# Where the next batch's capped attention runs: beside the experts, or beside the two uncapped attentions

### What is the reference?

```python
x = norm(x + L0_attn(x)); x = norm(x + L0_ffn(x))   # L0_attn: 16 heads of 16, capped: 50 * tanh(s / 50)
x = norm(x + L1_attn(x)); x = norm(x + L1_ffn(x))   # scan mixer; gated feed-forward
x = norm(x + L2_attn(x)); x = norm(x + L2_ffn(x))   # retention; L2_ffn is attention, 16 heads of 16, uncapped
x = norm(x + L3_attn(x)); x = norm(x + L3_ffn(x))   # 8 heads of 32 with one key head, uncapped; 8 experts, top 2, and a shared one
```

### Which lines change?

Front moves. In the three batches of the loop it now runs beside a2, a3, their projections and their closings, which have become one stage without barriers, written as generators (Resident, KeyAttention, TurnedClose, KeyNorm, put together by Rear); the experts run alone. The fourth batch keeps the old functions. In the joint stage there are 3 score banks and an output bank for the rear, 3 banks for Front, and one bank, kept by a Turner, through which the transposes of both programs go (the closings' second transposes use the output bank). Both programs now work on pieces of 4 blocks of 128 x 128 scores, where they had 8. The casts of queries and keys, which ScalarE made in a2 and a3, are made by GpSimd in the joint stage. The experts' first weights are loaded at the start of their stage, and no longer during a3's projection.

```diff
+class Turner:
+    def __init__(self, bank):
+        self.bank, self.released = bank, None
+    def claim(self, pe):
+        if self.released:
+            pe.wait_ge(*self.released)
+    def until(self, sem, n):
+        self.released = sem, n
...
 class CappedAttention:
...
-                if x[1] >= 3:
-                    pe.wait_ge(self.y_done, x[1] - 2)
...
+            self.turner.claim(pe)
...
             last.then_inc(self.turned, 1)
+            self.turner.until(self.untangled, i + 1)
...
 class Front:
...
-                                         lambda g: pace(33.0 + 2.7 * g))
+                                         turner, blocks, lambda g: pace(33.0 + 216.0 / 16 / self.attention_steps * g))
...
+class KeyAttention:
+    ROWS, BLOCKS, NS, NPB, AHEAD, INFLIGHT = 96, 4, 9, 6, 3, 4
+    GROUPS = {1: (-1, (6, 7, 8)), 4: (0, (0, 1, 2)), 7: (0, (3, 4, 5))}
+    CHUNKS_AT = (2, 1, 1, 2, 1, 1, 2, 1, 1)
...
+        for n in range(NH + 1):
+            for s in range(NS):
...
+                yield self.step(n, s)
+                if n < NH:
+                    scores(n, s)
+                    for i in self.chunks_of(n, s):
+                        maxima(n + 2, i)
+                if s in self.GROUPS:
+                    d, segs = self.GROUPS[s]
+                    if 0 <= n + d < NH:
+                        weigh(n + d, segs)
+                if s == 1 and n + 1 < NH:
+                    turn_maxima(n + 1)
+                if s == 2 and n + self.AHEAD < NH:
+                    turn_part(n + self.AHEAD, 0)
+                if s == 3 and n:
+                    turn_out(n - 1)
+                if s == 5 and n + self.AHEAD < NH:
+                    turn_part(n + self.AHEAD, 1)
...
+class Rear:
...
+        ring = [c.enter_context(psum(nc, f"{name}_ring{i}", [P, CH], F32)) for i in range(3)]
+        O = c.enter_context(psum(nc, f"{name}_o", [P, CH], F32))
...
+            a2 = KeyAttention(nc, early, core, name + "_a2", [(p2.moved[0], NT)], [(p2.moved[1], NT)], QK, V, Y,
+                              consts, ring, O, turner, Pb, Vh, at((-12, 17.0), (0, 40.0), (144, 193.0), (148, 197.0)), D=16,
+                              NH=16, k0=256, kper=True, scale=0.25)
...
+        a3 = KeyAttention(nc, c, core, name + "_a3", [(n3.normed, 2), (n3.p_normed, 1)], [(p3.moved[0], NT)], QK, V, Y,
+                          consts, ring, O, turner, Pb, None, at((-12, 241.0), (0, 260.0), (72, 386.0), (76, 391.0)), D=32, NH=8, k0=256,
+                          kper=False, scale=1.0 / 16.0)
...
 def batch(nc, whole, b, more, x_loaded, dram, out, W, WH, X, XT, Y0, ident, negq, negk, ones, BIAS, diag, NA, e50,
...
+        if more:
...
+                ahead = Front(nc, c, core, "next", raw, low, (xt_sent, 16), both("w0qkv"), Y0, (ident, identf, negk),
+                              e50, ROPE[0], stamps((0.0, 0.0), (33.0, 30.0), (256.0, 402.0)), turner, 4)
+                behind = Rear(nc, c, core, "rear", X, XT, W, spare, YT, Vh, wa, (wa_sent, 32), both("w3"), (ident, identf, negq),
+                              ROPE[1], eps, turner, lambda s: s)
+                with nc.Block() as block:
+                    @block.tensor
+                    def _(pe):
+                        weave(behind.tensor(pe), ahead.tensor(pe))
...
-                    @block.tensor
-                    def _(pe):
-                        weave(moe.tensor(pe), ahead.tensor(pe))
...
+                    if more:
+                        for p in range(2):
+                            ring.load_up(sp, p)
+                            ring.load_down(sp, p)
+                    weave(moe.sync(sp))
```

More of the change, by code:

```diff
@@ L1050, in __init__ @@
         self.RC = sb("RC", [P, self.NSL, self.NG])
[L1051 to L1055, removed]
+        self.Pb = [sb(f"P{i}", [P, blocks * P]) for i in range(self.NPB)]
+        self.Sp = [x[:, 0:blocks * P] for x in banks[0:2]]
+        self.TP = turner.bank[:, :].bitcast(BF16)
+        self.TO = turner.bank[:, 0:self.NSL * P]
+        self.O = banks[2]
         self.cast, self.q_stacked, self.k_stacked, self.pool_link = S("cast"), S("q_stacked"), S("k_stacked"), S("pool")
@@ L1281, in tensor @@
                     turn(*after[-1])
[L1282 to L1285, removed]
+                d, segs = self.groups.get(s, (0, ()))
+                if 0 <= n + d < NH:
+                    for x in segs:
+                        weigh(n + d, x)
                 if s == 3 and n:
-                    if after:
-                        pe.wait_ge(self.untangled, after[-1][1] + 1)
                     turn_out(n - 1)
@@ L1313, with __init__ @@
 class Front:
-    def __init__(self, nc, c, core, name, raw, low, raw_loaded, W, Y, consts, e50, rope, pace):
+    def __init__(self, nc, c, core, name, raw, low, raw_loaded, W, Y, consts, e50, rope, pace, turner, blocks):
         sb = lambda n, shape, dt=F32: c.enter_context(sbuf(nc, f"{name}_{n}", shape, dt))
-        banks = [c.enter_context(psum(nc, f"{name}_bank{i}", [P, CH * n], F32)) for i, n in enumerate((2, 2, 1, 1))]
+        banks = [c.enter_context(psum(nc, f"{name}_bank{i}", [P, n], F32)) for i, n in enumerate((blocks * P, blocks * P, CH))]
+        self.attention_steps = -(-NT * (NT + 1) // 2 // blocks)
         QK, V = sb("qk", [P, NT, 320]), sb("v", [P, NT, 64])
@@ L1530, in _, with __init__, bank, tensor @@
                     start_loads(sp, loads)
+class Resident:
+    def __init__(self, nc, core, name, XT, W, ready, banks, moves, when, squares=None):
+        S = lambda n: core.sem(f"{name}_{n}")
+        self.nc, self.XT, self.W, self.ready, self.banks, self.moves, self.when, self.squares = (
+            nc, XT, W, ready, banks, moves, when, squares)
+        cols = W[0].shape[2]
+        self.parts = [(a, min(a + 512, cols)) for a in range(0, cols, 512)]
+        self.made = [S(f"made{i}") for i in range(len(self.parts))]
+        self.moved = [S(f"moved{i}") for i in range(len(self.parts))]
+        self.DEEP = len(banks) // len(self.parts)
+    def bank(self, t, i):
+        return self.banks[(t * len(self.parts) + i) % len(self.banks)]
+    def tensor(self, pe):
+        for t in range(NT):
+            yield self.when(t)
+            if t == 0:
+                for w in self.ready:
+                    pe.wait_ge(*w)
+            for i, (a, e) in enumerate(self.parts):
+                if t >= self.DEEP:
+                    pe.wait_ge(self.moved[i], t - self.DEEP + 1)
+                mms = [m for k in range(KC) for m in pairs([x[:, k, t * P:(t + 1) * P] for x in self.XT],
+                                                           [w[:, k, a:e] for w in self.W])]
+                for j, (x, w) in enumerate(mms):
+                    last = self.nc.tensor.matmul(self.bank(t, i)[:, 0:e - a], x, w, start=(j == 0),
+                                                 stop=(j == len(mms) - 1))
+                last.then_inc(self.made[i], 1)
+    def scalar(self, act):
+        nc = self.nc
+        for t in range(NT):
+            yield self.when(t)
+            act.wait_ge(self.made[0], t + 1)
+            src = self.bank(t, 0)
+            if self.squares is not None:
+                nc.scalar.activation(self.squares[:, t, :], src[:, 0:self.squares.shape[2]], ACT.Square)
+            for j, (dst, u, v) in enumerate(self.moves[0]):
+                last = nc.scalar.activation(dst[:, t, :], src[:, u:v], ACT.Copy)
+            last.then_inc(self.moved[0], 1)
+    def vector(self, dve):
+        if len(self.parts) == 1:
+            return
+        for t in range(NT):
+            yield self.when(t)
+            dve.wait_ge(self.made[1], t + 1)
+            (dst, u, v), = self.moves[1]
+            self.nc.vector.tensor_copy(dst[:, t, :], self.bank(t, 1)[:, u:v]).then_inc(self.moved[1], 1)
@@ new lines, with __init__, sums, wide @@
+class TurnedClose:
+    PAIRS = NT // 2
+    def __init__(self, nc, c, core, name, X, XT, Y, YT, places, ready, W, identf, eps, banks, bank, turner, when):
+        S = lambda n: core.sem(f"{name}_{n}")
+        self.nc, self.X, self.XT, self.Y, self.YT, self.ready, self.W = nc, X, XT, Y, YT, ready, W
+        self.identf, self.eps, self.banks, self.bank, self.turner, self.when = identf, eps, banks, bank, turner, when
+        self.at = {t: s * (max(g for _, g in places.values()) + 1) + g for t, (s, g) in places.items()}
+        self.y_turned, self.y_taken, self.made, self.var_done, self.root, self.scaled = (
+            S("y_turned"), S("y_taken"), S("made"), S("var"), S("root"), S("scaled"))
+        self.normed, self.turned, self.high_taken, self.taken, self.link = (
+            S("normed"), S("turned"), S("high_taken"), S("taken"), S("v"))
+        sb = lambda n, shape: c.enter_context(sbuf(nc, f"{name}_{n}", shape, F32))
+        self.ST, self.MV, self.RS, self.NM = sb("st", [P, NT, 6]), sb("mv", [P, NT, 2]), sb("rs", [P, NT]), sb("nm", [P, NT])
+    def sums(self, t):
```

(161 more changed lines are left out.)

550 lines of the change are left out of this document (490 added, 60 removed).

### Where does the old version spend its time?

One profiled execution on the slowest core, in us unless ns is written; L12 is line 12 of the kernel. 1 busy time (PEld: TensorE's weight loads), 2 busy tenths in 40 slices (PEclk: granted clock), 3 DMA queues, 4 the chain that ended last, 5 costly groups with the idle time before them and its releaser, 6 DMA issues. The chain is left out here.

```text
span 4251.8 us, 80658 instructions
## 1 busy us (share of the span) xinstructions
PE 3450.7 (81%) x30440; PEld 2509.3 (59%) x30546; DVE 2382.5 (56%) x5530; ACT 1960.0 (46%) x3124; POOL 957.8 (23%) x1688
## 2 busy tenths in 40 slices
PE   0678978697997887869898798887889879786998
PEld 0455755475765565547666575564666557555676
DVE  5326558565444566755554545866454364585656
ACT  1684236443665334634367423553446643264431
POOL 2300114223220203321321011323132102143212
PEclk9898989798998798969899889897999879798899
DMA  8001000100211100010120100001012110001012
GB/s 306 12 21 60 6 1 1 53 2 31 76 33 41 60 6 1 1 52 2 53 71 29 63 26 6 2 13 41 1 68 66 46 60 6 1 2 43 1 53 95
DMA packets 52147, 160.29 MB, mean 38 GB/s; under 512 B 7718, under 2 KB 9128, under 8 KB 47176
## 3 DMA queue, kind: packets, MB, share of 16 engines
q1 hardware_dynamic: 51784, 155.41, 10.2%
HBM read 132.71 MB, written 22.68 MB: 37 GB/s over the span
## 5 line engine op out<-in xcount | busy, mean ns | idle before, releaser
L759 DVE TENSOR_REDUCE a_MX<-a_S 128x1 f32<-128x512 f32 (+2 forms) x864 | 445.8, 551 | 79.5 <-PE a_S L576 61.1
L703 ACT ACTIVATE a_P<-a_S 128x1024 f32<-128x1024 f32 (+1 forms) x360 | 333.8, 939 | 301.5 <-PE a_S L549 301.4
L572 PE MATMUL a_S<-a_KT,a_QT 96*128 96x512 bf16 (+2 forms) x864 | 303.0, 362 | 65.4 <-DVE a_MX L759 55.6
L1303 ACT ACTIVATE next_a_P<-next_bank 128x1024 f32<-128x1024 f32 (+1 forms) x240 | 225.3, 939 | 237.8 <-PE next_bank L1231 196.9
L549 PE MATMUL a_S<-a_QT,a_KT 99*128 99x128 bf16 (+6 forms) x1680 | 291.8, 281 | 3.8 <-ACT a_P L703 2.6
L2653 POOL TENSOR_TENSOR h_hl<-h_g,h_hh 128x512 fp32r<-128x512 f32 (+1 forms) x102 | 131.0, 1285 | 453.3 <-DVE h_hh L119 453.3
L1310 ACT ACTIVATE next_a_P<-next_a_P 128x1024 f32<-128x1024 f32 (+1 forms) x240 | 231.4, 966 | 0.0
L612 PE MATMUL a_O<-a_P,a_Vh 128*32 128x128 f32 (+1 forms) x5184 | 225.2, 276 | 3.6 <-POOL a_P L313 1.2
L313 POOL TENSOR_SCALAR_AFFINE_SELECT a_P<-a_P 128x128 f32<-128x128 f32 (+2 forms) x360 | 126.4, 363 | 377.5 <-ACT a_P L703 357.1
L612 PEld LDWEIGHTS a_O<-a_P,a_Vh 128*32 128x32 f32 (+1 forms) x5184 | 182.0, 118 | 24.0 <-issue 11.4
L1255 PE MATMUL next_bank<-next_a_P,next_a_Vh 128*32 128x128 f32 x3456 | 152.0, 292 | 54.2 <-ACT next_a_P L1310 38.2
(11 more groups left out here) (1145 smaller groups left out, 10002.4 us busy)
## 6 DMA issues: line engine op xcount, KB each, us to landing
h_shares<-gates SPq DMA_DIRECT2D x48, 256.0 KB, 4.4
f3uph<-cut_wup_h SPq DMA_DIRECT2D x12, 768.0 KB, 5.6
f3upl<-cut_wup_l SPq DMA_DIRECT2D x12, 768.0 KB, 7.2
f_w0f<-tern_w0f SPq DMA_DIRECT2D x6, 1024.0 KB, 6.7
f3dnh<-cut_wdn_h SPq DMA_DIRECT2D x15, 384.0 KB, 3.4
f3dnl<-cut_wdn_l SPq DMA_DIRECT2D x15, 384.0 KB, 4.0
X<-in_x SPq DMA_DIRECT2D x8, 512.0 KB, 3.7
out_tokens<-X SPq DMA_DIRECT2D x8, 512.0 KB, 2.6
```

The lines of the kernel that those rows point to most:

```text
L572: last = nc.tensor.matmul(dst, QT[0:ROWS, u, 0, qb * P:(qb + 1) * P], KT[0:ROWS, u if kper else 0, 0, a * P:e * P], start=True, stop=(e <= ...
L703: nc.scalar.activation(Pb[(u * NS + s) % NPB][:, 0:w], src[:, 0:w], ACT.Exp, scale=50.0 if cap else scale).then_inc(exp_done, 1)
L759: nc.vector.tensor_reduce(MX[:, qb, (a // 4):(a // 4) + 1], S1[(u * NC + ci) % 2][:, 0:(e - a) * P], AX.X, ALU.max).then_inc(mx_taken, 1)
L1303: nc.scalar.activation(self.Pb[g % self.NPB][:, 0:w], self.Sp[g % 2][:, 0:w], ACT.Tanh, scale=0.25 / 50.0).then_inc(self.tanh_done, 1)
```

### How fast was the old version?

| | |
|---|---|
| median of 3 runs | 4217.72 us |
| the profiled execution's own time, its span | 4253.49 us, 4251.8 us |
| TensorE, matmuls | 3450.7 us, 81% |
| VectorE | 2382.5 us, 56% |
| ScalarE | 1960.0 us, 46% |
| GpSimd | 957.8 us, 23% |
| granted TensorE clock, mean | 0.897 |

### Faster or slower?

Run time went up by 2.3%.

The kernel takes 4322.38 us, median of four runs (4316.53 to 4328.64), beside 4224.89 us before in the same series: a ratio of 1.0228, 95% interval 1.0185 to 1.0271. It is slower by some 97 us, 32 for each of the three batches of the loop. The profiled execution took 4316.53 us, its span is 4314.7 us; the profile of before was taken in an execution of 4253.49 us, above its median, so that the two traces differ by 63 us, 21 a batch, and not by 97.

The account below looks back on a forecast made before the run. TensorE was to limit the joint stage: 515 us against a break-even of about 572 saves 57 us a batch, 171 in all, giving 4047 us; predicted 4050 us, range 3940 to 4200.

Parts of the forecast that it names:

- TensorE's busy time in the three attentions: Joint stage: TensorE's work by busy time, 196.22 + 146.47 + 114.09 = 457 us, was still to limit.
- waits for row maxima would be filled: Joint stage: TensorE's waits for VectorE's maxima (21.8 us before) filled with the other attention's matmuls; part of 530 to 515 us.
- TensorE's clock would be granted more often: Joint stage: clock, 0.82 in the second attention before, granted more often; part of going from 530 to 515 us.
- this idle time: Joint stage: 58 us of TensorE idle time, left by a stage of 515 us with 457 us of work.
- The experts alone: Experts' stage without Front: 172.80 us a batch, as in the last batch before.
- late weight loads: Experts' stage: some 5 us a batch, an estimate, for weight loads that used to be fetched earlier.
- The strongest way to slower: Joint stage: fixed order and shared banks let any late engine stop both programs; 593 us, kernel about 4280; slower by over 1%: 0.14.

### Why was the prediction wrong?

The main cause: to share the stage with the next batch's capped attention, the two uncapped attentions were written anew, and in that form they are slower by themselves. With the capped attention put back beside the experts, the new attentions alone took 466.3 us a batch where the old ones had taken 420.3, and the kernel took 4388 us, 3.6% above before; with the move it takes 2.3% above. By the stages of one batch the move itself gains 26 us, and the rewriting loses 46.

- The prediction made the joint stage from TensorE's busy time in the three attentions, 457 us, and a share of 86% that TensorE would be busy, which gives 530 us; it took off 15 more, since waits for row maxima would be filled with the other attention's matmuls, ends of one stretch would overlap the next, and TensorE's clock would be granted more often, and arrived at 515. So it left TensorE 58 us of idle time. The stage took 597 us, with TensorE busy for 459 of them, 77%, and idle for 138. The step that failed is this idle time: it is 79 of the 82 us.
- The two old attentions alone had left TensorE idle for 78 us of their 420. So 19 of the 79 us are filling that was expected and did not come. 30 more are in the new attentions when they run alone (107 us idle of 466), and 30 come when the capped attention joins them (138 of 597). That the new code might cost something by itself has no term in the prediction.
- The busy time was right by luck. The new attentions keep TensorE busy for 359 us and not 343, and the capped one adds 100 to that and not 114.
- That waits for maxima would be filled is right of those waits, and wrong of the idle time. In the heads of the first attention (the stretch in which scores, exponentials and weighted sums are made) TensorE waited for maxima 13.3 us before, 9.3 us in the new attentions alone and 3.1 us in the joint stage. But its waits for ScalarE to empty a bank of scores went from 0.9 to 8.3 and then to 23.5 us. With both attentions' heads taken together, the capped attention brought 72 us of matmuls and made them 87 us longer. Laying more of it between the heads, where TensorE had been idle for 31 us, left 31 us idle there, and the kernel was no faster (4343 us for 4322).
- That TensorE's clock would be granted more often came true: 0.92 in the joint stage, 0.88 in the two old attentions of the same batch. It was not enough.
- The experts alone were taken at 173 us and 5 for late weight loads; they take 183, of which 12 lie between the last norm and the next batch's first matmul, with the store of the result and the load of the next input. A small term, 5 us.
- The strongest way to slower had nearly the measured numbers (77% busy, 593 us). It gave as reasons the fixed order of both programs, one bank for all transposes and three banks for scores. Of these, the bank for transposes is a small part: split in two, so that maxima and queries no longer exclude each other, it gave back 6 us of the joint stage. With the tanh of the capped attention left out, which frees ScalarE for 71 us, the joint stage fell by 13.5 us, so its turn at the scores is a part of the price of sharing, too. What the rival did not name is that of the 82 us over the forecast 46 are there without a second program.

Where the 46 us lie: 38 in the heads, 16 in the closings, -8 in the rest. In the heads of the first and of the second attention, pieces of 4 blocks, with the steps cut to them, cost 13.5 and 3.1 us, shown by going back to pieces of 8 with separate banks for scores and for maxima and with the transposes' bank in two parts; the separate banks and parts give 4.7 and 1.4 us before that. 6 and 10 us are not explained. The pieces of 8 need those separate banks: with all in one ring of three tiles they made the heads 21 and 8 us longer, not shorter. Nor do they fit beside a second program: two score tiles of two banks, two banks for maxima, one for the output and one for transposes are eight, and the joint stage uses eight for both programs. The Trainium skill, PSUM — Partial Sum Buffer, Specifications (TRN2), gives 8 banks per partition; no run here shows another number. In the closings the longer time is read from the trace, not tested: in the last one, four groups of transposes of the normalised rows go one after the other through one bank, with waits of 4.8, 1.5 and 1.5 us for the bank to be emptied by VectorE.

The Trainium skill, Perfetto Trace Analysis, Optimization Strategy, says that stages with different limits may gain by being interleaved, and that gaps which repeat on the engine that should be busy can mean too little SBUF or PSUM for the next tile. The trace agrees with the first: the interleaving gains 26 us. On the second it agrees in part: with three single banks TensorE's waits for a score bank in the first heads grew from 0.9 to 8.3 us, and to 23.5 beside the second program; but two more banks, for the maxima alone, made the heads of the attentions without a second program only 1.1 and 1.4 us shorter. The same page, Identifying the Most-Contended Engine, says that TensorE's matmul busy share is no good measure of how close it is to its roofline, and that its headroom is to be judged by MFU or by the busy share of weight loads. Here neither busy share told the room for a second program: in the first heads of the new attentions, alone, matmuls were busy for 154 of 187 us and weight loads for 97, and none of the 33 us without a matmul was filled.

### What carries over to other kernels?

A move that needs the code at the new place rewritten is two changes, and each wants its own price: run the rewritten part alone first. Before a stage is given a second program, look at its stretches one by one: an average of 82% busy was 98% and 89% where most of the work lay, and what TensorE stood idle in the new attentions, 107 us of 466, grew to 138 with the second program instead of being filled. And count PSUM (the banks that matmuls write to): to leave room for the second program the first had to work in smaller pieces, and pieces of 8 blocks in separate banks, without a second program, made its stage 23 us shorter (469.0 to 445.7).

### What did the runs show of the hardware?

A wait that was taken away came back under another name: in the rewritten attentions, with banks of their own for the maxima, 8.3 us of TensorE's waits for exponentials went, and its waits for the maxima rose from 9.3 to 21.8 us, so the first heads were only 1 us shorter (186.7 to 185.6). A list of waits tells who came last, not what the time would be without it.

With pieces of 8 blocks and all in one ring the granted clock in the first heads was 0.85 on average, where it was 0.97 or 0.98 in the other runs of the new attentions alone: of its levels, 1.2 and 2.4 GHz, the lower was granted for some 30% of the stretch, an estimate from that mean. TensorE stood idle there 41 of 207 us, against 33 of 187 with pieces of 4. As many matmuls kept it busy for 166.1 us, against 148.3 with pieces of 8 in separate banks at 0.97. So of the 39 us between these two runs some 18 go with the clock and some 21 with the longer idle time (41 us for 20); which of the two came first is not shown.
